# Bilinear sampling stage rebuilt: hats on ScalarE, the next tap's image on TensorE, two block widths

## The edit

ScalarE makes all hats of a tap as relu(1 - |shift - offset|), three groups, the first two while the tap before runs. TensorE makes the combined image of the next tap with two accumulating matmuls by diagonal weights for each 8 rows; ScalarE moves the first 50 rows out to a buffer `ahead` and after the tap into the image, and VectorE copies the other 48 rows from PSUM. The raw offsets have three buffers, the tap's place is added to the offset in the `offsets` stage by the bias, and GpSimd makes three operations over both coordinates in place of eight. The products of a row are one VectorE instruction over overlapping windows. There are two block widths, 4 and 3 columns, in place of five (1 to 5), and the rows are nested `If`s, so the first missing row leaves them all. What lies beyond 4 columns or 6 rows goes through loops of up to 28 column blocks and 113 rows, where each turn tests whether it is wanted, and where VectorE makes the hats. The zero-bordered image is smaller (14,672 in place of 24,120 elements).

```diff
-WX, WY = 5, 6
+WX, WY = 4, 6
+TWICE = 3
 ROUND = 1.5 * 2 ** 23
 RB = 64
-LOW = -59
-CR, CC = SROWS + 1 + 60 - LOW, W + 1 + 64 - LOW
-NBX, NBY = 24, 20
+REACH = 2 * H + 1
+NBX = REACH // WX + 1
 RELS = H - SROWS
 TAPS = 9
-COLUMN_ORDER = [1, 5, 2, 4, 3]
 RROWS = 2 * H - SROWS
+LATE = 6
+EARLY_ROWS = RROWS - LATE * ROWS
+PITCH = 2 * W + WX
+TOP = H - RELS
+ORIGIN = W
+IMG = ORIGIN + (2 * H + SROWS) * PITCH
...
+                nc.scalar.activation(b[:, :], b[:, :], ACT.Identity, bias=place_of[:, :])
...
+        maps = [sb(f"maps{m}", [P, RROWS * MW]) for m in range(2)]
+        image = sb("image", [P, IMG])
+        ahead = sb("ahead", [P, EARLY_ROWS * W])
+        raw = sb("raw", [P, 3, 2, SP])
+        base = sb("base", [P, 2 * SP])
+        hats = sb("hats", [P, 2, WX + TWICE, SP])
+        late_hats = sb("late_hats", [P, WY - TWICE, SP])
+        part = sb("part", [P, WX, SP])
         total = sb("total", [P, SP])
+        diag = sb("diag", [P, 2, P])
...
+        pi = ctx.enter_context(nc.psum_tensor("pi", [P, LATE, 512], F32))
...
+        chunks = [slice(r, min(r + ROWS, EARLY_ROWS)) for r in range(0, EARLY_ROWS, ROWS)]
+        NEARLY = len(chunks)
+        NCHUNK = NEARLY + LATE
...
+                offsets_of(0)
+                sp.wait_ge(s_z, 1)
...
+                offsets_of(1)
+                offsets_of(2)
+                for k in range(3, TAPS):
+                    sp.wait_ge(s_tap, k - 2)
+                    offsets_of(k)
...
+                    pool.wait_ge(s_off[k % 3], (k // 3 + 1) * 16 * 2 * STRIPS)
+                    here = raw[:, k % 3, :, :].rearrange("p m f -> p (m f)")
+                    nc.gpsimd.tensor_tensor(here, here, base[:, :], ALU.add)
+                    pool.drain()
+                    nc.gpsimd.tensor_scalar(here, here, -1.0, float(H), ALU.max, ALU.min)
+                    pool.drain()
+                    nc.gpsimd.tensor_tensor(here, here, base[:, :], ALU.subtract)
...
+                def ends_back(k):
                     pe.wait_ge(s_end, k + 1)
                     nc.tensor.transpose(pt[0:4, 0:P], ends[:, :], ident[:, :]).then_inc(s_lt, 1)
-                pe.wait_ge(s_c, 16 * len(consts))
+                def chunk(rows, n, bank):
+                    out = pi[:, bank, 0:n * W]
+                    nc.tensor.matmul(out, diag[:, 0, :], strips[0][:, rows, :], start=True, stop=False)
+                    nc.tensor.matmul(out, diag[:, 1, :], strips[1][:, rows, :], start=False, stop=True)\
+                      .then_inc(s_im, 1)
+                ends_back(0)
+                pe.wait_ge(s_m, 16 * 2 * STRIPS)
+                for k in range(1, TAPS):
+                    pe.wait_ge(s_diag, k)
+                    pe.wait_ge(s_seam, k)
+                    for i, rows in enumerate(chunks):
+                        if i >= LATE:
+                            pe.wait_ge(s_ev, NEARLY * (k - 1) + i - LATE + 1)
+                        chunk(rows, rows.stop - rows.start, i % LATE)
+                        if i == 1:
+                            ends_back(k)
+                    for n in [*range(1, LATE), 0]:
+                        last = max(i for i in range(NEARLY) if i % LATE == n)
+                        pe.wait_ge(s_ev, NEARLY * (k - 1) + last + 1)
+                        r = EARLY_ROWS + n * ROWS
+                        chunk(slice(r, r + ROWS), ROWS, n)
...
+                def tap_weights(k):
                     for m in range(2):
-                        last = nc.scalar.activation(rel[m][:, :], raw[:, k % 2, m, :], ACT.Copy)
-                    last.then_inc(s_copied, 1)
+                        last = nc.scalar.activation(diag[:, m, :], ident[:, :], ACT.Copy,
+                                                    scale=gvec[:, k + 9 * m:k + 9 * m + 1])
+                    last.then_inc(s_diag, 1)
+                def hats_at(here, k, m, low, count):
+                    for n in range(count):
+                        nc.scalar.activation(here[:, n, :], raw[:, k % 3, m, :], ACT.Abs, scale=-1.0,
+                                             bias=rtab[:, bass.ds(low + n, 1)])
+                    act.drain()
+                    nc.scalar.activation(here, here, ACT.Relu, scale=-1.0, bias=one[:, :]).then_inc(s_hat, 1)
+                def position_hats(k):
+                    act.wait_ge(s_lim, k + 1)
+                    ylo = act.value_load(lim_i[1:2, 0:1], min_val=RB - H, max_val=RB + H)
+                    xlo = act.value_load(lim_i[3:4, 0:1], min_val=RB - W, max_val=RB + W)
+                    hats_at(hats[:, k % 2, 0:WX, :], k, 1, xlo, WX)
+                    hats_at(hats[:, k % 2, WX:, :], k, 0, ylo, TWICE)
+                    return ylo
+                def last_hats(k, ylo):
+                    hats_at(late_hats[:, :, :], k, 0, ylo + TWICE, WY - TWICE)
+                tap_weights(1)
+                for h in range(2):
+                    r = slice(h * RROWS // 2, (h + 1) * RROWS // 2)
+                    nc.scalar.activation(centre[:, r, :], strips[0][:, r, :], ACT.Copy, scale=gvec[:, 0:1])\
+                        .then_inc(s_half, 1)
+                ylo = position_hats(0)
+                last_hats(0, ylo)
+                for k in range(1, TAPS):
+                    for i, rows in enumerate(chunks):
+                        act.wait_ge(s_im, NCHUNK * (k - 1) + i + 1)
+                        n = (rows.stop - rows.start) * W
+                        nc.scalar.activation(ahead[:, rows.start * W:rows.stop * W], pi[:, i % LATE, 0:n], ACT.Copy)\
+                            .then_inc(s_ev, 1)
+                    ylo = position_hats(k)
+                    act.wait_ge(s_tap, k)
+                    nc.scalar.activation(centre[:, 0:EARLY_ROWS, :],
+                                         ahead[:, :].rearrange("p (r c) -> p r c", c=W), ACT.Copy)\
+                        .then_inc(s_half, 1)
+                    if k + 1 < TAPS:
+                        act.wait_ge(s_im, NCHUNK * k)
+                        tap_weights(k + 1)
+                    last_hats(k, ylo)
...
+                dve.drain().then_inc(s_seam, 1)
                 with dve.Fori(0, 3) as ki:
                     with dve.Fori(0, 3) as kj:
                         k = 3 * ki + kj
...
+                        after = dve.value_load(slot3[0:1, bass.ds(kj, 1)], min_val=0, max_val=2)
+                        odd = dve.value_load(parity[0:1, bass.ds(k, 1)], min_val=0, max_val=1)
                         dve.wait_ge(s_held, k + 2)
                         range_ends(bass.ds(after, 1))
-                        top = RB + H + 3
+                        top = RB + H
                         yhi = dve.value_load(lim_i[0:1, 0:1], min_val=0, max_val=top)
-                        ylo = dve.value_load(lim_i[1:2, 0:1], min_val=RB - H - 2, max_val=top)
+                        ylo = dve.value_load(lim_i[1:2, 0:1], min_val=RB - H, max_val=top)
                         xhi = dve.value_load(lim_i[2:3, 0:1], min_val=0, max_val=top)
-                        xlo = dve.value_load(lim_i[3:4, 0:1], min_val=RB - W - 2, max_val=top)
+                        xlo = dve.value_load(lim_i[3:4, 0:1], min_val=RB - W, max_val=top)
+                        dve.wait_ge(s_hat, NHAT * k + 1)
+                        limits(k + 2)
+                        dve.wait_ge(s_half, k + 2)
                         def held(value, low, high):
                             return nc.s_assert_within(
                                 value, low, high,
                                 skip_runtime_bounds_check_because="the If keeps a block's start within the range")
...
+                        def hat(n, count=1):
+                            return hats[:, bass.ds(odd, 1), n:n + count, :]
+                        def clamp(dst, m, low):
+                            v.tensor_scalar(dst, raw[:, bass.ds(kj, 1), m, :], rtab[:, bass.ds(low, 1)],
+                                            rtab[:, bass.ds(low + 1, 1)], ALU.max, ALU.min)
+                        def products(y, x0, columns):
+                            corner = held(y, RB - H, top) * PITCH + held(x0, RB - W, top) \
+                                - (RB * PITCH + RB) + (H * PITCH + ORIGIN)
+                            here = image[:, bass.ds(corner, (SROWS - 1) * PITCH + W + columns - 1)]
+                            win = bass.AP(tensor=here.tensor, offset=here.offset,
+                                          ap=[here.ap[0], [1, columns], [PITCH, SROWS], [1, W]])
+                            v.tensor_tensor(part[:, 0:columns, :].rearrange("p m (r c) -> p m r c", c=W), win,
+                                            hat(0, columns).rearrange("p a m (r c) -> p (a m) r c", c=W), ALU.mult)
+                        def row(y, x0, columns, hat_y):
+                            products(y, x0, columns)
                             dve.drain()
...
                             left = columns
                             while left > 1:
@@ -1735,48 +1843,63 @@
```

(163 more changed lines are left out.)

34 lines of the change are left out of this document (12 added, 22 removed).

## The computation

```python
def _bilinear_gather(inp, py, px):          # inp (B, 2, H, W), py and px (B, 9, H, W)
    y0, x0 = jnp.floor(py), jnp.floor(px)
    ly, lx = py - y0, px - x0
    ...
    def corner(yi, xi, w):
        m = ((yi >= 0) & (yi < H) & (xi >= 0) & (xi < W)).astype(inp.dtype)
        idx = jnp.clip(yi, 0, H - 1) * W + jnp.clip(xi, 0, W - 1)
        g = jax.vmap(lambda f, i: jnp.take(f, i.reshape(-1), axis=-1))(inp_flat, idx)
        return g.reshape(B, C, K, H, W) * (w * m)[:, None]
    ...                                     # sum of the four corners
...
catmap = jnp.concatenate([maxmap, avgmap], axis=1)
off = conv3x3(catmap, w_off) + b_off        # 18 channels: dy and dx of nine taps
py = ys + ki - 1.0 + dy
px = xs + kj - 1.0 + dx
vals = _bilinear_gather(catmap, py, px)
conv = jnp.einsum('bckhw,ock->bohw', vals, w_def.reshape(1, 2, 9)) + b_def
bnout = (conv - mu) * jax.lax.rsqrt(var + 1e-05) * gamma + beta
return x * jax.nn.sigmoid(bnout)
```

## The kernel as it stood

| | us |
|---|---|
| median of 3 runs | 4782.56 (4780.79 to 4785.02) |
| profiled execution, its own time | 4777.51 |
| its span in the trace | 4775.7 |
| VectorE busy in the span | 3476.3 (73%) |
| TensorE busy | 3510.8 (74%) |
| ScalarE busy | 1124.9 (24%) |
| GpSimd busy | 1765.2 (37%) |
| VectorE busy in 3900 to 4530 us, of 630 | 470.69 |

### One profiled run, no edit

One profiled execution on the slowest core, in us unless ns is written; L12 is line 12 of the kernel. 1 busy time (PEld: TensorE's weight loads), 2 busy tenths in 40 slices (PEclk: granted clock), 3 DMA queues, 4 the chain that ended last, 5 costly groups with the idle time before them and its releaser, 6 DMA issues. The chain is left out here.

```text
span 4775.7 us, 79671 instructions
## 1 busy us (share of the span) xinstructions
PE 3510.8 (74%) x31576; PEld 1447.0 (30%) x31576; DVE 3476.3 (73%) x4520; ACT 1124.9 (24%) x1967; POOL 1765.2 (37%) x1084
## 2 busy tenths in 40 slices
PE   4989999999989999989899999999996510000013
PEld 2433333333334343334333333433342100000000
DVE  3959686877878786969596867778785037777768
ACT  1322323232314141323223232313141210101112
POOL 2616253444435352526262534444330052133013
PEclk9999999999999999999999999999998555555555
DMA  1020202122020202020202021120202640000037
GB/s 51 21 51 22 52 19 55 29 42 44 29 43 32 53 20 52 21 52 21 51 22 52 20 54 32 40 45 22 35 24 46 101 76 8 10 12 15 1 150 291
DMA packets 148495, 216.94 MB, mean 45 GB/s; under 512 B 92972, under 2 KB 130348, under 8 KB 141196
## 3 DMA queue, kind: packets, MB, share of 16 engines
q1 hardware_dynamic: 132332, 147.84, 13.4%
q10 hardware_dynamic: 15648, 62.79, 6.3%
HBM read 72.24 MB, written 60.87 MB: 28 GB/s over the span
## 5 line engine op out<-in xcount | busy, mean ns | idle before, releaser
L1034 DVE TENSOR_TENSOR prods<-pb,windows 128x896 f32<-128x896 f32 x1792 | 1833.6, 1081 | 123.6 <-PE pb L1269 113.2
L1291 PE MATMUL po<-prods,w 64*64 64x448 f32 x14784 | 1748.0, 542 | 12.2 <-ACT taken L764 7.4
L1269 PE MATMUL pb<-parts,sel_p 64*64 64x448 bf16 x7168 | 794.2, 371 | 59.0 <-DVE prods L1034 55.5
L1291 PEld LDWEIGHTS po<-prods,w 64*64 64x64 f32 x14784 | 642.4, 134 | 334.2 <-issue 143.8
L628 POOL TENSOR_SCALAR x_bin<-x_in,bin_s,bin_t 64x784 bf16<-64x784 f32 x240 | 715.0, 2979 | 46.7 <-issue 46.7
L1625 PE MATMUL pt<-ident,ends 128*4 128x128 f32 x10 | 3.7, 373 | 701.0 <-DVE ends L1666 701.0
L1269 PEld LDWEIGHTS pb<-parts,sel_p 64*64 64x64 bf16 x7168 | 233.7, 106 | 877.5 <-DVE prods L1034 711.6
L764 ACT ACTIVATE taken<-po 64x448 f32<-64x448 f32 x224 | 120.4, 538 | 1066.5 <-PE po L1291 1065.2
L1364 PE MATMUL po<-prods,wdyn 128*64 128x448 f32 x1792 | 353.9, 545 | 13.5 <-DVE x_cur L979 6.8
L637 POOL TENSOR_TENSOR rest<-hat 64x448 f32<-64x448 f32 x112 | 127.3, 1136 | 529.3 <-ACT hat L723 529.3
L607 POOL TENSOR_TENSOR rstd<-var_eps,neg_half 128x1 f32<-128x1 f32 (+1 forms) x49 | 29.2, 597 | 763.4 <-DVE var_eps L895 760.6
(11 more groups left out here) (158 smaller groups left out, 4191.2 us busy)
## 6 DMA issues: line engine op xcount, KB each, us to landing
x_in<-in_x SPq DMA_DIRECT2D x112, 224.0 KB, 2.8
x_scratch<-x_cur SPq DMA_DIRECT2D x16, 1568.0 KB, 5.1
x<-x_scratch SPq DMA_DIRECT2D x16, 1568.0 KB, 10.1
out<-y ACTq DMA_DIRECT2D x16, 1568.0 KB, 9.9
prods<-windows ACTq DMA_DIRECT2D x128, 97.5 KB, 6.1
prods<-windows SPq DMA_DIRECT2D x128, 97.5 KB, 6.7
parts<-high SPq DMA_DIRECT2D x448, 14.0 KB, 1.8
parts<-mid SPq DMA_DIRECT2D x448, 14.0 KB, 1.8
```

The costliest lines, as they stand in the source:

```text
L1034: v.tensor_tensor(duo_slots(c, t).rearrange("p h (r c) -> p h r c", c=W), pb2[(i * BC + c * NDUO + t) % 2][:, :, 0:CH] .rearrange("p h (r ...
L1269: last = mm(bank(i, n, place(t, half))[s * C:(s + 1) * C, :], sel_p[rows_of, 8 * s + t % 8, :], parts[number % 2][rows_of, t // 8, :], sta ...
L1291: last = mm(po[s != half][half * C:(half + 1) * C, 0:CH], w1[rows_of, k, :], at_q, start=q == half, stop=q == NGROUPS - 1)
```

## Timing with the edit

Faster: a run takes 3.0% less time than it did.

| | us |
|---|---|
| median after, 4 runs | 4638.4 (4631.36 to 4645.44) |
| median before, 4 runs of the same set | 4781.99 (4780.79 to 4785.02) |
| ratio | 0.9697, 95% interval 0.9682 to 0.9712 |
| profiled execution after, its own time | 4645.44 |
| its span in the trace | 4643.7 |

The kernel is 143.6 us faster by the medians. The two profiled spans differ by 132.0 us. The rest is mostly in the `offsets` stage, which took 143.2 us in the trace before and 152.4 us after.

What follows compares the result with a forecast made beforehand. The prediction took VectorE to bound the sampling stage; 68 + 140 + 45 - 40 - 55 - 10 = 148 us less gave about 4635 us, range 4565 to 4715, chance 0.93 for faster.

Steps and rivals of the forecast that it cites:

- Rows: Sampling stage, 35 rows on VectorE: clamp and hat difference go, four products become one instruction; roughly 2 us each, 68 us less.
- Between taps: Eight boundaries between taps: image sum's second half, column clamps, hats and gaps go; mean 36 us becomes about 18, 140 less.
- Start: Start of the sampling stage: offsets loaded first, three GpSimd passes instead of eight, first hats from ScalarE; 45 us less.
- The repeated rows of the five-column tap: The five-column tap exceeds the four-column block: three rows come again at about 11 us, hats on VectorE; 40 us back.
- Empty loop turns: Fallback path of that tap: 28 and 113 almost all empty loop turns at an estimated 0.4 us each; 55 us back.
- TensorE: Next tap's image: some 43 us of fp32 matmuls at the low clock, just exceeding the shortest taps; 10 us back.
- The other side, 5000 us: Far loops: each turn restarts instruction fetch, 141 turns cost about 420 us instead of 55; chance of slower 0.06.

## Afterwards

### Why the prediction was right in its total, and which steps missed

The main cause: in the sampling stage nearly everything waits for VectorE, and VectorE got through its part of the stage 146 us sooner, by the traces. The stage goes through nine taps, the positions of a 3x3 filter; a row is one vertical shift within a tap, and a boundary is what VectorE does from the last sum of one tap to the first product of the next. Of the 146 us, 50 are the start (107.0 to 57.0 us up to the first product), 85 are VectorE's busy time in the nine taps (485.1 to 399.9), and 86 are its idle time there outside one gap; the gap itself costs back 76 us, in which VectorE now walks empty loops. Two runs show that both work and code count. With the hats (the interpolation weights) made by VectorE again the changed kernel took 4806.68 us in place of 4638.4, with 91 us more busy and 60 us more idle in the taps. The kernel before, with no arithmetic taken out but only code that this data never enters, took 4714.73 us in place of 4778.41, and its idle time in the taps fell by 79 us. The two overlap, so they don't add up to the gain.

The prediction said 4635 us, and 4638.4 were measured. Its steps:

- **Rows, right in kind and too large.** It gave 2 us to each of 35 rows, 68 us. Rows of four columns went from 10.42 to 8.80 us and rows of three from 8.72 to 7.17, 1.6 each; the last row of a tap gained only about 1, since the clamp and gap behind it belong to the boundary. That is 51 us. The prediction took the edge clamp off with its gap, but the gap of about 0.27 us in front of each product stayed. A gap of 0.17 us also came in front of the multiplication by the row's hat, in the first three rows of a tap.
- **Between taps, right and too small.** It expected 36 us to become 18, 140 us less over eight boundaries. The mean went from 36.3 to 13.8 us, the gap of the loops aside, 180 less; but the first row of most taps now meets GpSimd's work and is about 3 us longer, some 22 us in all against the kernel before, so about 158. The prediction counted 67.6 us of gaps in front of the column clamps as gone together with the clamps (10.8 of them lay in the start). With the clamps kept and only the untaken code removed, the gaps were gone too: for the most part they were jumps over the large blocks of other widths.
- **Start, near.** 45 expected, 50.0 measured. VectorE's wait for GpSimd in front of the first range ends went from 28.3 to 6.4 us and the second from 10.0 to 3.6, and the 10.8 us in front of tap 0's clamps are gone. Removing the untaken code alone shortened the start by 12.3 us; no run takes the rest apart.
- **The repeated rows of the five-column tap, right.** 40 expected; from the end of its three regular rows to the end of the repeated ones 43 us pass, and the three rows before them, now of four columns, are 6 us shorter in all, beyond the 1.6 each counted above, so 37.
- **Empty loop turns, too small.** 0.4 us a turn and 55 us were expected; the trace shows a gap of 75.8 us, and cutting 134 of the 141 turns took 68.7 us off the time, 0.51 us a turn (0.55 by the gap). The estimate came from gaps between rows, which hold no loop counter and no way back.
- **TensorE, wrong.** It expected 43 us of matmuls per image at the low clock, and 10 us of waiting in the shortest taps. There is no such wait. In the boundary to tap 1 the matmuls start at 3968.45 us, after 40 us in which TensorE was idle, and the granted clock goes from 0.53 (the 1.2 GHz level, with a first part of the rise) to 1.00 (2.4 GHz) right behind:

```profile
3968.00:3973.00 5.00, 4.55 (x7) 2.32 (x8) 2.71 (x4) 4.93 (x5) 2.47 (x1) 0.53 0.29 77
3973.00:3990.00 17.00, 16.53 (x48) 7.99 (x46) 15.10 (x12) 11.20 (x15) 13.12 (x3) 1.00 0.00 1
```

  The columns are as in the table of stages. The image is done at about 3990 us, 22 us after its start, and VectorE's copy of it comes at 4035.39. In the shortest tap that makes an image, three rows of three columns, the matmuls ran from 4038.5 to 4060.2 us, the last 15.6 of them with one matmul per 0.75 us where the first took 1.5 each, and the copy came at 4074.67. With those 15.6 us doubled they would have ended at about 4075.9, an estimate of 1 us of waiting even at the low clock. So the time of the image was set too high at either clock, and the step that failed took the clock of a stretch in which TensorE was idle for the clock of the work that the change puts there.
- **The other side, 5000 us, did not come.** It needed a restart of instruction fetch of 3 us in each loop turn. In the changed kernel a turn costs 0.51 us. The Trainium skill, page "Runtime: NRT & Kernel Launch", section "Instruction fetch mechanics", says that a taken branch stalls when its target lies outside the pages of code that are held. The traces are in line with it, though they don't show which code is held: a turn of these loops costs 0.51 us, while the gap at the end of each tap, in front of its range ends, is 2.3 us in the changed kernel and 5.0 us with the hats' code in it.

The measured terms add up: 51 + 158 + 50 - 37 - 76 = 146 us less, which is what the stage shrank in the traces; the medians differ by 143.6. The total came out so close by luck, as the misses cancelled: the prediction was too hopeful by 17 us for the rows and 21 for the loops, and too cautious by 18, 5, 3 and 10 us for boundaries, start, repeated rows and TensorE.

Putting the image on TensorE was worth much less than moving the hats. With the image made by ScalarE and VectorE again the kernel took 4669.53 us, 31 more, since VectorE's copy of 3.0 us a tap stands where a sum of 6.1 us stood, and in the new order that sum would meet GpSimd and take about 10.8.

### What to carry to other kernels

When one engine bounds a stage, count its instructions and also the code that it has to jump over: blocks that the data never enters cost 64 us here, though none of their arithmetic ran. A general fallback loop is cheap in front of its `If` and dear inside; when it is entered once, each of its empty turns is paid, so bound the loops by the range that was read. Price a TensorE job by a matmul at either clock level, if the clock of the stretch is that of an idle engine.

### What the hardware showed that was not expected

- **Jumps.** VectorE stood idle for up to 10.8 us in front of a tap's first clamp in the kernel before, and for 0 with the blocks of unused widths and the unused loops taken out. A turn of the empty loops, with its comparison and its branches, cost 0.51 us by the time that cutting them saved. It isn't a fixed price: with VectorE making the hats, the gap of the same 141 turns grew from 75.8 to 100.3 us, though the loops' code was the same.
- **GpSimd and VectorE hold each other up.** Beside a GpSimd instruction the difference of two vectors of four partitions by one number took 2.91 us (0.15 alone), and a product 6.43 us (2.61 alone); GpSimd's addition took up to 6.61 us (3.5 alone). Reductions with one input, beside the same GpSimd work, stayed at 0.96. The Trainium skill, page "GPSIMD Engine Reference", section "1. Specifications", says that GpSimd shares its SBUF interfaces with VectorE, with contention for VectorE's instructions in a 2-port mode or with two SBUF inputs. The trace agrees for those with two inputs, which are the ones stretched in the changed kernel. In the kernel before, the clamps, with one vector input, are stretched too (1016 ns each for the column clamps in the taps, 684 in the changed kernel); no trace here shows the mode that they ran in. The contact isn't constant over a GpSimd instruction: the small difference right behind the one of 2.91 us, of the same shape, took 0.15 within the same GpSimd instruction by the trace, whose spans of GpSimd are rough. One more GpSimd instruction of 5.5 us in six taps, which nothing waited for, cost 19 us.
- **Clock.** The last stage runs at 0.50 after all of these kernels (552 ns a broadcast), so the rise within the taps gives nothing back there.
